# A separate order of products for the last turn of a graph layer with residual and layer norm (8 graphs, one core)

## What was changed

The last turn takes its groups of products from a list of its own, with the steps at which they are put and the range of blocks `t` of each. Before, its order was (1,1), (2,0), (2,1), (3,0), turning of half 0, (3,1), turning of half 1. Now it is (1,1), (2,0), (3,0), blocks 0 and 1 of (2,1), turning of half 0, blocks 2 and 3 of (2,1), (3,1), turning of half 1. ScalarE copies half 0 one count of `product_done` earlier, and its root for the deviation of half 0 now stands ahead of its copy of half 1 instead of behind it.

```diff
+    LAST_PRODUCTS = [(1, 1, 1, 0, W), (6, 2, 0, 0, W), (12, 3, 0, 0, W), (13, 2, 1, 0, 2), (14, 2, 1, 2, W), (18, 3, 1, 0, W)]
...
             def copy_products(b, k):
-                act.wait_ge(product_done, b * NG + NG - NS // 2 + k + 1)
+
+                early = k == 0 and is_last(b + 1)
+                act.wait_ge(product_done, b * NG + NG - NS // 2 + k + 1 - early)
                 act.activation(YT[:, k, :], Y[:, k, :], ACT.Copy).then_inc(yt_copied, 1)
...
+            def last_deviation(k):
+                act.wait_ge(last_step, LAST_STEPS * k + 7)
+                act.activation(std[:, HT * k:HT * (k + 1)], sq_sum[:, HT * k:HT * (k + 1)], ACT.Sqrt, bias=eps_ln[:, 0:1],
+                               scale=1.0 / C).then_inc(last_std, 1)
...
                         if not first and COPY_YT[k] == s + NF:
+                            if last and k == 1:
+                                last_deviation(0)
                             copy_products(b - 1, k)
...
             batch(B, False, True)
-            for k in range(2):
-                act.wait_ge(last_step, LAST_STEPS * k + 7)
-                act.activation(std[:, HT * k:HT * (k + 1)], sq_sum[:, HT * k:HT * (k + 1)], ACT.Sqrt, bias=eps_ln[:, 0:1],
-                               scale=1.0 / C).then_inc(last_std, 1)
+            last_deviation(1)
...
-            def products(q, R, k):
+            def products(q, R, k, t0=0, t1=W):
...
-                for t in range(W):
+                for t in range(t0, t1):
                     for h in range(2):
                         last = pe.matmul(Y[C * h:C * (h + 1), k, :], Z[:, W * R + t, :], K[:, R, 2 * k + h, t, :],
                                          start=(R == 0 and t == 0), stop=(R == NS - 1 and t == W - 1))
-                last.then_inc(product_done, 1)
+                if t1 == W:
+                    last.then_inc(product_done, 1)
 
             def batch(b, first, last):
                 for s in range(NF):
-                    if not first:
+                    if last:
+                        for step, R, k, t0, t1 in LAST_PRODUCTS:
+                            if step == s:
+                                products(b - 1, R, k, t0, t1)
+                    elif not first:
                         for R, k in GROUPS_AT[s + NF]:
                             products(b - 1, R, k)
```

## What the kernel has to compute

```python
def _L0_gnn_ref(x, W, U, w_scale):            # W is adj (8, 2048, 2048), x is (8, 2048, 64)
    Ws = 0.5 * (W + jnp.swapaxes(W, -1, -2))
    A = jax.nn.sigmoid(U @ U.T)               # U is (2048, 16), the same A for every graph
    K = Ws * A[None, :, :]
    d = jax.lax.rsqrt(jnp.maximum(K.sum(axis=-1), EPS))
    K = K * d[:, :, None] * d[:, None, :]
    return w_scale * jnp.einsum('bnm,bmc->bnc', K, x)

x = _layernorm(x + _L0_gnn_ref(x, adj, L0_gnn_U, L0_gnn_w_scale), axis=-1)
```

## Where the time went without the edit

| | |
|---|---|
| median of 3 runs | 516.19 us (515.44 to 518.32) |
| time of the profiled execution | 515.9 us |
| its span | 514.1 us |
| granted TensorE clock, mean | 0.992 |
| busy: TensorE matmul, VectorE, ScalarE, GpSimd | 495.2, 349.7, 272.8, 214.6 us |
| share of TensorE in the chain that ended last | 93% |
| last products of the program (L736) | 499.35 to 503.00 us |
| last operation of VectorE (L590) | starts at 510.39 us, 0.69 us |
| stores of the last graph | 2 x 256 KB, median 2.6 us from issue to landing |

### Profiler output for the unedited kernel

How to read it: one execution, slowest core, us unless ns; L and a number is a source line. 1 busy time by engine, 2 the same in 40 slices (tenths; PEclk the granted TensorE clock), 3 DMA queues, 4 the chain that set the end, 5 groups by cost and what they waited for, 6 DMA issues and landing times.

```text
span 514.1 us, 11391 instructions
## 1 busy us (share of the span) xinstructions
PE 495.2 (96%) x3276; PEld 312.5 (61%) x3276; DVE 349.7 (68%) x921; ACT 272.8 (53%) x888; POOL 214.6 (42%) x189
## 2 busy tenths in 40 slices
PE   7898999999999999999999999999999999999991
PEld 6557555676657556675747566665747666675530
DVE  4667765677847776767847776677747777577416
ACT  4799444564627445564627555464526655365500
POOL 2132304275423934266331934257241845247200
PEclk9999999999999999999999999999999999999996
DMA  7699979999599988999699996999699996996111
GB/s 227 204 361 338 376 234 261 363 311 367 179 337 342 373 290 246 330 346 373 193 311 349 372 334 209 337 335 377 197 306 346 370 366 175 342 335 212 39 44 41
DMA packets 145088, 147.14 MB, mean 286 GB/s; under 512 B 54960, under 2 KB 104112, under 8 KB 145072
## 3 DMA queue, kind: packets, MB, share of 16 engines
q1 hardware_dynamic: 145072, 146.95, 88.4%
HBM read 142.74 MB, written 4.19 MB: 286 GB/s over the span
## 4 chain that ended last, share of the span: by engine, by line
PE 93%; ACT 3%; DVE 2%; issue 1%; POOL 0%; DVEq 0%; POOLq 0%
PE Y L736 44%; PE FB L689 24%; PE MB L713 20%; ACT A L410 1%; PE MB L723 1%; PE Y L658 1%; PE Y L634 1%; PE Y L660 1%; ACT K L423 1%; ACT K L415 0%; ACT HY L406 0%; DVE HY L509 0%; DVE HY L576 0%; DVE HY L584 0%; DVE HY L582 0%
## 5 line engine op out<-in xcount | busy, mean ns | idle before, releaser
L736 PE MATMUL Y<-K,Z 128*64 128x512 f32 x1024 | 231.9, 598 | 0.0
L423 ACT ACTIVATE K<-MB 128x512 f32<-128x512 f32 (+3 forms) x288 | 149.6, 525 | 93.1 <-PE MB L713 90.6
L335 POOL TENSOR_TENSOR K<-K,A 128x512 f32<-128x512 f32 x96 | 122.0, 1278 | 141.8 <-DVE K L522 141.2
L522 DVE TENSOR_TENSOR FB<-FB,K 128x512 f32<-128x512 f32 (+1 forms) x224 | 126.8, 579 | 62.1 <-PE FB L689 59.8
L736 PEld LDWEIGHTS Y<-K,Z 128*64 128x64 f32 x1024 | 68.5, 136 | 124.2 <-issue 124.2
L713 PE MATMUL MB<-ident,K 128*128 128x128 f32 x960 | 140.5, 273 | 1.0 <-ACT K L423 1.0
L529 DVE CUSTOM_DVE_ANT_0 K<-FB,A 128x512 f32<-128x512 f32 (+1 forms) x224 | 126.3, 574 | 7.7 <-DVE FB L522 0.2
L689 PE MATMUL FB<-ident,L 128*128 128x128 f32 x768 | 113.4, 275 | 0.3 <-DVE deg_parts L529 0.2
L713 PEld LDWEIGHTS MB<-ident,K 128*128 128x128 f32 x960 | 111.1, 140 | 3.0 <-issue 2.6
L689 PEld LDWEIGHTS FB<-ident,L 128*128 128x128 f32 x768 | 87.5, 140 | 27.2 <-issue 18.6
L522 DVE TENSOR_TENSOR K<-FB,K 128x512 f32<-128x512 f32 x96 | 66.0, 688 | 51.8 <-PE FB L689 51.5
(11 more groups left out here) (69 smaller groups left out, 209.5 us busy)
## 6 DMA issues: line engine op xcount, KB each, us to landing
K<-in_adj SPq DMA_DIRECT2D x80, 1024.0 KB, 9.2
L<-in_adj SPq DMA_DIRECT2D x96, 512.0 KB, 6.9
Z<-in_x SPq DMA_DIRECT2D x32, 128.0 KB, 7.0
HY<-in_x SPq DMA_DIRECT2D x8, 512.0 KB, 8.8
out<-HY SPq DMA_DIRECT2D x7, 512.0 KB, 4.8
out<-HY SPq DMA_DIRECT2D x2, 256.0 KB, 2.6
K<-in_L_gnn_U SPq DMA_DIRECT2D x1, 128.0 KB, 3.2
ws<-in_L_gnn_w_scale SPq DMA_DIRECT2D x1, 0.5 KB, 5.7
```

Source lines behind the costliest of these rows:

```text
L335: pool.tensor_tensor(K[:, I, S, t, :], K[:, I, S, t, :], A[:, a_at[n]:a_at[n + 1]], ALU.mult).then_inc(pool_joined, 1)
L423: act.activation(K[:, S, I, t, 0:P * w], MB[:, j % NMB, 0:P * w], ACT.Copy, accum_out=deg_parts[:, W * S + t, part:part + 1]).then_inc(mir ...
L522: dve.tensor_tensor(goal, bank, own, ALU.add).then_inc(add_done, 1)
L736: last = pe.matmul(Y[C * h:C * (h + 1), k, :], Z[:, W * R + t, :], K[:, R, 2 * k + h, t, :], start=(R == 0 and t == 0), stop=(R == NS - 1 ...
```

## A guess before measuring

The prediction took TensorE up to half 0's turning, then VectorE's two halves, to bound the last 27 us. VectorE's second half starts 1.8 us earlier: 516.19 - 1.8 = 514.4 us, between 513.3 and 515.8.

## On the chip

Change in run time: -0.36%.

| | before | after |
|---|---|---|
| median | 516.40 us (515.44 to 518.32, 8 runs) | 514.37 us (513.84 to 515.67, 8 runs) |
| ratio after / before | | 0.9964, 95% interval 0.9953 to 0.9975 |
| time of the profiled execution | 515.9 us | 513.84 us |
| its span | 514.1 us | 512.0 us |
| granted TensorE clock, mean | 0.992 | 0.993 |

The kernel is 2.03 us faster (516.40 - 514.37), 0.4%; the interval stands for 1.3 to 2.4 us. The forecast was 1.8 us and 514.4 us, counted from 516.19 us, the median of the first three runs of the kernel before.

The account below looks back on a forecast made before the run.

Parts of the forecast that it names:

- What bounds the tail: Last 27 us: VectorE's two gapless halves bound the end before; afterwards TensorE ends last and VectorE idles 0.75 us.
- the slack: Between VectorE's halves in the last turn: first half ends at 502.8 us, half 1 arrives 503.5 to 503.6, idle 0.75.
- Whether the new order adds a wait: Last turn: band 3 of x is scaled by 489.9 us, before its group would start at 491.0, so no added wait.
- The start of half 0: VectorE's first half in the last turn: starts at about 497.0 us, 2.55 us earlier, as half 0 is turned sooner.
- TensorE's end: Last products, group (3,1): end at about 502.1 instead of 503.0 us, through about 0.65 us less idle and slightly cheaper switches.
- From there to the gain: After the last products: half 1 reaches VectorE by 503.5 to 503.6 us; second half starts 1.8 us earlier than 505.36.
- The root: ScalarE's root for half 0: would run at 501.55 us and be done before the copy of half 1 at 502.1.
- The way to the other side: If VectorE's first half started late, the root holds half 1's copy until 504.4: 0.5 us later, 516.7 us; no separate chance.

## Review

### Why the prediction was right, and which sizes were off

The measured gain is 2.03 us (516.40 to 514.37 us, ratio 0.9964, interval 0.9953 to 0.9975). Its main cause is that VectorE no longer has both halves of the last graph's norm to do after TensorE is nearly through: half 0 reaches VectorE 2.48 us earlier, counted from the start of the products of (2, 0) (9.53 us instead of 12.01), and half 1, which now decides when the second half starts, is ready for it 0.76 us earlier than before, since TensorE no longer waits for the copy of half 0. Together they let the second half start 1.65 us earlier (16.09 instead of 17.74).

**What bounds the tail.** The prediction read from the chain that VectorE's two halves ran without a gap before, half 1 lying turned for about a microsecond, so that the end hung on VectorE's first start; and that afterwards TensorE would be last. Both hold. After the change the chain goes through TensorE to the turning of half 1, and VectorE idles 0.74 us between its halves; 0.75 was forecast. With the turning of half 0 moved two blocks of products later, the products end as they did (14.68 against 14.70 us) and VectorE's second half starts 1.24 us later. VectorE idles only 0.27 us of this between its halves, held by the root that stands ahead of the copy of half 1; the rest is its own late start, which does count once the slack is used up. Moved two blocks earlier, the turning gives VectorE a start 0.96 us earlier and makes the second half 0.76 us later: past the slack, TensorE counts. The split of the group between these two places is what gets both.

**Whether the new order adds a wait.** The prediction had band 3 of x scaled before its group starts. It was: the 40 matmuls ahead of the turning take 8.80 us without a gap, and with the 24 behind it 14.17 us, the same as 48 and 16 before (10.52 + 3.65).

**The start of half 0.** 2.55 us earlier was forecast, 2.48 measured. The forecast took a group as 3.45 us from 10.47 for three, which is 3.49; the spacing in the trace is 3.43 to 3.44 (7.09 us for two groups against 3.65 for one, 10.52 for three), so nothing came of the slip.

**TensorE's end.** The prediction had the last products end 0.9 us earlier, 0.65 for the copy that TensorE no longer waits for and the rest, about 0.25, for cheaper switches. This is the term that was mis-sized: 0.76 us was measured (14.70 against 15.46). The idle for the copy was 0.70 us. The other 0.06 is that the turning now starts that much ahead of the recorded end of the products before it (495.87 against 487.13 + 8.80 = 495.93); from the start of the turning to the next products it is 0.59 us in both. With the turning put ahead of the whole group (2, 1), so that TensorE waits for the copy again, the products end at 15.46 as before: the whole 0.76 goes with that wait.

**From there to the gain.** The change is worth 1.65 us by the trace, not the 1.8 forecast. The forecast had half 1 at VectorE at 503.5 to 503.6 us, in the middle 503.55. On the scale of the kernel before, whose products of (2, 0) start at 487.54, it came at 503.63 (487.54 + 16.09), because TensorE ended at 502.24 instead of 502.1. The other 0.08 us lies in the start that it was compared with: the forecast took 505.36 us from the chain, where VectorE's second half in fact starts at 505.28.

**From the trace to the time.** The time fell by 2.03 us, 0.4 more than the trace assigns to the changed stretch. The interval of the ratio (1.3 to 2.4 us) holds both 1.65 and 1.8. Between the two profiles 0.41 us of offset are already there when the products of (2, 0) start, and an offset of 0.58 us is there at 64 us, where both programs do the same (64.18 and 63.60 us); in the traces of four variants of the changed kernel the same place lies between 63.81 and 64.42. Whether the 0.4 us of the medians is such scatter isn't shown, as only one run of each kernel has a trace. The forecast also started from 516.19 us, where eight runs give 516.40; from there it would have said 514.6. So the close agreement of 514.4 with 514.37 owes a few tenths to chance.

**The root.** It was forecast to run before the copy of half 1 was due, and did: it was done at 501.51, and the last products ended at 501.83. The Trainium skill, "ScalarE: Activation LUTs", section "Table sets: the hidden batching unit", says that cheap functions such as copy are part of every table set, while a switch between sets costs microseconds. The trace agrees that a root between two copies costs no load: between the root and the copy ScalarE shows 0.36 us of idle time, ended by TensorE's products. With the root put back behind the copy the second half started 0.31 us later; so by the trace this part of the change is worth 0.31 us of the 1.65. That kernel took 515.00 us against 516.09 for the kernel before beside it, a gain of 1.09 instead of 2.03; the intervals of the two ratios overlap (0.9970 to 0.9992 and 0.9953 to 0.9975), so the medians don't settle the size.

**The way to the other side.** The prediction named it: with VectorE's first half as late as before, the root would hold the copy of half 1 and cost 0.5 us. Moving the root alone, with the products in the old order, did this: the second half started 0.36 us later, and the medians were 516.63 against 516.09 us, which by themselves do not settle it. In the changed kernel the condition was not met: the root had 0.3 us to spare.

### What to carry to other kernels

When a result comes in parts and each part has a serial finish, order the last products so that the first part is complete as early as its inputs allow, and put its turning amid the products of the other part, where its copy has just ended: earlier leaves TensorE idle (0.70 us here), later starves the finish. Here the copy had ended 1.00 us before the turning started (494.87 and 495.87), so one block of products, 0.86 us, would by estimate have covered it too; that place was not run, and with VectorE already idle for 0.74 us between its halves it would not by itself have moved the end. Look for the place by writing both arrivals at the finishing engine side by side; the later of "first part finished" and "second part arrived" is the only one that counts, and moving one helps until they meet. An in-order engine that serves both branches must have its work in the order in which it becomes ready: the same move of one root gained 0.31 us in one order of the products and cost 0.36 us in the other, both by the trace.

### What the runs showed of the hardware

Two operations of ScalarE with no wait between them overlap in the records by about 0.1 us: in the kernel with half 0 turned behind the whole group (2, 1), the copy behind the root starts at 503.23 with the root recorded to 503.32, and in the kernel with the root put back, the root behind the copy starts at 502.81 with the copy recorded to 502.92. The Trainium skill, "ScalarE: Activation LUTs", section "What ACT_TABLE_LOAD costs", gives about 93 ns for two such operations back to back, and the trace agrees. On VectorE the same is seen where the second half follows the first without a wait: 503.37 + 0.69 = 504.06 against a start at 503.98. Where one operation of ScalarE was held by another, estimates that added up recorded durations put VectorE's second half 0.10 to 0.17 us too late in the three variants concerned (17.5, 16.55 and 18.2 us against 17.33, 16.40 and 18.10); this overlap is more than half of it each time.

In all six profiles TensorE issues a group of products at the same pace, so that the 48 matmuls take 10.52 us in each of the three that have them in one piece; the places inside the tail repeat to 0.01 or 0.02 us, while the start of the products of (2, 0) wanders between 487.13 and 487.88 us. For a change of a third of a per cent at the end of a kernel, the distance from an anchor just ahead of it tells more than the total time does.
